# Ones multiplied on TensorE from the start, embedding products over more slots, and fills in place of identity turns

### What is the reference?

```python
def _derivative(q, p, drive, coupling, bias):
    i_couple = jnp.tanh(q) @ coupling.T
    dq = q - q ** 3 / 3.0 - p + drive + i_couple + bias
    dp = EPSILON * (q + ALPHA - BETA * p)
    return (dq, dp)
# _rk4_step: four derivatives in sequence, then q and p are clipped to +-20
# scan over 64 steps; coupling is (512, 512)
...
scale_shift = emb @ W_emb + b_emb            # emb: (128, 1, 512), W_emb: (512, 1024)
scale, shift = jnp.split(scale_shift, 2, axis=-1)
xn = _rms_norm(x, g_norm) * (1.0 + scale) + shift
qkv = xn @ W_qkv                             # 16 heads of 32
q, k = _rms_norm(q, g_q), _rms_norm(k, g_k)
attn = softmax(q @ k.T * d ** -0.5)
o = attn @ v
return o + o @ W_out
...
x = x + recurrence(cond, cond, x, coupling, bias)
x = x + attention(x, cond, W_emb, b_emb, g_norm, W_qkv, g_q, g_k, W_out)
```

### What was edited?

TensorE multiplies a tile of ones (128 x 128 with 128 x 512, float16) from the beginning: 20 products before the first column maximum is waited for, then 3, 3 and 2 between the waits for the next ones, 18 behind the product that spreads the maximum, and 2 behind each of the four groups of low coupling products in stage 0. Fills begin with stage 1, and the identity turns of stages 18 to 21 give way to fills. The embedding's 32 products, two a slot in slots 1 to 16 before, are spread: two a slot in slots 2 to 11 and one a slot in slots 12 to 23; the two steps that make the gain of them move from slots 17 and 18 to 25 and 26. VectorE's table of waits that were met long ago makes 105 such waits in place of 50.

```diff
--- before.py
+++ after.py
@@ -183,6 +183,7 @@
         q_limit, p_limit = scaled_factors[:, 2 * STAGES:2 * STAGES + 2], scaled_factors[:, 2 * STAGES + 2:2 * STAGES + 4]
 
 
+        warm = sb("warm", [P, N], F16)
         x_all = sb("x_all", [P, T, CB])
         cond_sb = sb("cond_sb", [P, C, B])
         q_first = sb("q_first", [P, CB])
@@ -268,7 +269,7 @@
         emb_done, emb_step, emb_ready = sem("emb_done"), sem("emb_step"), sem("emb_ready")
         wqkv_hi_ready, wqkv_lo_ready = sem("wqkv_hi_ready"), sem("wqkv_lo_ready")
         wout_hi_ready, wout_lo_ready = sem("wout_hi_ready"), sem("wout_lo_ready")
-        eps_col_ready = sem("eps_col_ready")
+        eps_col_ready, warm_ready = sem("eps_col_ready"), sem("warm_ready")
         gqk_ready, gqk_step = sem("gqk_ready"), sem("gqk_step")
 
 
@@ -307,7 +308,7 @@
         oT_hi_ready, oT_lo_ready, Y_ready, Y_copied, resid_ready, y_ready = (
             sem(n) for n in ("oT_hi_ready", "oT_lo_ready", "Y_ready", "Y_copied", "resid_ready", "y_ready"))
 
-        DVE_LINE_UP = [(17, 20), (48, 51), (77, 81), (92, 92), (107, 112), (129, 132), (140, 142), (150, 152), (173, 173), (191, 193), (198, 203), (216, 223), (233, 233), (254, 254)]
+        DVE_LINE_UP = [(7, 19), (12, 19), (29, 29), (34, 39), (49, 49), (56, 59), (67, 69), (74, 79), (92, 99), (109, 109), (115, 119), (127, 129), (134, 139), (152, 159), (169, 169), (175, 179), (187, 189), (199, 199), (205, 209), (212, 219), (227, 229), (234, 239)]
         ACT_LINE_UP = [(1, 3), (34, 35), (48, 51), (62, 92), (70, 72), (82, 84), (115, 116), (135, 148), (145, 148), (167, 180), (177, 180), (199, 212), (209, 212), (231, 244), (234, 244), (247, 253)]
 
         def line_up(eng, table, n):
@@ -393,7 +394,8 @@
         XG_AT, HI_AT, LO_AT = [5, 5], [6, 7], [6, 9]
         TURN_AT, ROW_SQ_AT, MEAN_AT, ROW_AT, RMS_AT = [6, 7, 8, 9], 14, 16, 18, 18
 
-        FILL_FROM, OPEN_AT, OPEN_TURNS, FILL_PIECE = 17, (18, 19, 20, 21), 4, 256
+        FILL_FROM, FILL_PIECE = 1, 256
+        WARM_LOAD, WARM_SCALE, WARM_LOW = [20, 3, 3, 2], 18, 2
         QKV_AT, WIDE_AT, MOVED_FROM = 10, (10, 11, 16, 17, 18, 20, 21, 22), 2
         PRODUCTS = 3 * C
         QK_COPY_AT, V_COPY_AT = [21, 22, 30, 31], [42, 43]
@@ -406,7 +408,8 @@
         DRIVE_AT, LASTS = [13, 15, 19, 29], KT_COPY_AT[1] + 1
 
 
-        EMB_AT, EMB_PER_SLOT, GS_AT, SHIFT_HI_AT, SHIFT_LO_AT, SHIFT_AT = 1, 2, [12, 17, 18], [14, 15, 16, 17], [15, 17, 19, 21], 18
+        EMB_SLOTS = [2 + j // 2 for j in range(20)] + [12 + j for j in range(12)]
+        GS_AT, SHIFT_HI_AT, SHIFT_LO_AT, SHIFT_AT = [12, 25, 26], [14, 15, 16, 17], [15, 17, 19, 21], 18
         SHIFT_COPY_AT = [29, 30, 34, 35, 42, 43]
 
         PIECE = 256
@@ -516,18 +519,16 @@
         def _(pe):
             def background(slot):
 
-                if EMB_AT <= slot < EMB_AT + 2 * C * C // EMB_PER_SLOT:
-
-                    if slot == EMB_AT:
+                for j in (j for j in range(2 * C * C) if EMB_SLOTS[j] == slot):
+                    if j == 0:
                         pe.wait_ge(wemb_in, 16)
-                    for j in range(EMB_PER_SLOT):
-                        chunk, k = divmod((slot - EMB_AT) * EMB_PER_SLOT + j, C)
-                        to = (ps_shift, ps_gain)[chunk // C][:, chunk % C, :]
-                        chunk = (chunk + C) % (2 * C)
-                        mm = pe.matmul(to, wemb_f32[:, k, chunk * P:(chunk + 1) * P], cond_sb[:, k, :],
-                                       start=(k == 0), stop=(k == C - 1))
-                        if k == C - 1:
-                            mm.then_inc(emb_done, 1)
+                    chunk, k = divmod(j, C)
+                    to = (ps_shift, ps_gain)[chunk // C][:, chunk % C, :]
+                    chunk = (chunk + C) % (2 * C)
+                    mm = pe.matmul(to, wemb_f32[:, k, chunk * P:(chunk + 1) * P], cond_sb[:, k, :],
+                                   start=(k == 0), stop=(k == C - 1))
+                    if k == C - 1:
+                        mm.then_inc(emb_done, 1)
                 for tile, i in [(-1, slot - SHIFT_AT + QKV_AT)] + at(slot):
                     if tile >= 0 and i in TURN_AT:
                         turn(tile, [c for c in range(C) if TURN_AT[c] == i])
@@ -603,6 +604,12 @@
                     if r == PRODUCTS - 1 and n1 == N:
                         mm.then_inc(qkv_done, 1)
 
+            def warm_up(count):
+
+
+                for _ in range(count):
+                    pe.matmul(psum[:, 6, :], warm[:, 0:P], warm[:, :], start=True, stop=True)
+
             def couple(n):
 
                 first, second = range(2), range(2, C)
@@ -634,7 +641,8 @@
                     for k in range(C):
                         pe.wait_ge(coup_lo_ready, k + 1)
                         products(coup_lo, tanh_first, [k], range(C))
-                if n >= FILL_FROM and n not in OPEN_AT and halves_at(n - 1) < 3:
+                        warm_up(WARM_LOW)
+                if n >= FILL_FROM and halves_at(n - 1) < 3:
                     pe.wait_ge(input_ready, 2 * n + 1)
                     fill(1)
                 pe.wait_ge(input_ready, 2 * n + 2)
@@ -643,10 +651,7 @@
                     mm = products(coup_lo, tanh_moved[t % 2], [k], range(C), after=(moved_ready, t))
                     if k == C - 1:
                         mm.then_inc(moved_used, 1)
-                if n in OPEN_AT:
-                    for _ in range(OPEN_TURNS):
-                        pe.transpose(psum[:, 7, 0:P], ident[:, :], ident[:, :])
-                elif n >= FILL_FROM:
+                if n >= FILL_FROM:
                     fill(2)
                 products(coup_hi, tanh_delta, first, first, after=(delta_ready, 2 * n + 1))
                 products(coup_hi, tanh_delta, first, second[:1])
@@ -664,8 +669,14 @@
                               start=True, stop=True, skip_group_check=True)
 
             pe.wait_ge(ones_ready, 1)
+            pe.wait_ge(warm_ready, 1)
+            for c, count in enumerate(WARM_LOAD):
+                if c:
+                    pe.wait_ge(max_ready1, c + 1)
+                warm_up(count)
             pe.wait_ge(max_ready1, C + 1)
             pe.matmul(psum[:, 7, 0:1], ones[:, :], coup_max[:, C:C + 1], start=True, stop=True).then_inc(max_spread, 1)
+            warm_up(WARM_SCALE)
             pe.wait_ge(ident_ready, 1)
             for n in range(INST):
                 couple(n)
@@ -1336,6 +1347,7 @@
                 for e in range(2):
                     o = dve.memset(half_rows[h * D:(h + 1) * D, e:e + 1], 1.0 if h % 2 == e else 0.0)
                 o.then_inc(half_rows_ready, 1)
+            dve.memset(warm[:, :], 1.0).then_inc(warm_ready, 1)
             find_scale()
             for n in range(INST):
                 (stage0, stage1, stage2, stage3)[n % STAGES](n // STAGES)
```

### What does the profiler show before the change?

One profiled execution on the slowest core, in us unless ns is written; L12 is line 12 of the kernel. 1 busy time (PEld: TensorE's weight loads), 2 busy tenths in 40 slices (PEclk: granted clock), 3 DMA queues, 4 the chain that ended last, 5 costly groups with the idle time before them and its releaser, 6 DMA issues.

```text
span 450.7 us, 23577 instructions; the slowest of 8 cores (447.7 to 450.7 us)
## 1 busy us (share of the span) xinstructions
PE 422.0 (94%) x7310; PEld 317.2 (70%) x7310; DVE 402.0 (89%) x2623; ACT 315.5 (70%) x1699; POOL 290.3 (64%) x620
## 2 busy tenths in 40 slices
PE   0399999999999999999999999999999999899995
PEld 0399777767777777777767776777676767678873
DVE  2899799999999999999999999999999995778860
ACT  1457576677878787978687778777886774866751
POOL 2438587448788778877777777777778674032443
PEclk9999999999999999999999999999999999999998
DMA  7990000010002000200110020002000201565431
GB/s 150 335 345 19 4 4 2 4 27 4 4 4 73 3 5 5 71 4 4 33 46 3 5 64 12 4 4 74 4 4 4 75 3 24 157 197 162 150 114 70
DMA packets 10500, 25.67 MB, mean 57 GB/s; under 512 B 1800, under 2 KB 1800, under 8 KB 9992
## 3 DMA queue, kind: packets, MB, share of 16 engines
q1 hardware_dynamic: 9800, 23.60, 17.1%
q10 hardware_dynamic: 576, 0.56, 0.5%
HBM read 15.64 MB, written 8.39 MB: 53 GB/s over the span
## 4 chain that ended last, share of the span: by engine, by line
PE 82%; DMA 4%; DVE 4%; POOL 2%; issue 2%; SPq 2%; ACT 1%; POOLq 0%; ACTq 0%; DVEq 0%
PE psum L613 29%; PE psum L625 18%; PE psum L601 17%; PE psum L745 5%; PE psum L527 3%; DMA cond_sb<-cond_T 3%; PE psum L620 2%; PE psum L722 2%; PE psum L564 1%; SPq L472 1%; PE psum L711 1%; PE psum L703 1%; DMA v_scratch<-v_row 1%; POOL head_rms L1466 1%; PE psum L648 1%
## 5 line engine op out<-in xcount | busy, mean ns | idle before, releaser
L613 PEld LDWEIGHTS psum<-tanh_delta,coup_hi 128*128 128x128 f16 x4096 | 121.1, 96 | 35.1 <-DVE tanh_delta L1208 12.8
L613 PE MATMUL psum<-tanh_delta,coup_hi 128*128 128x16 f16 x4096 | 143.7, 170 | 1.0 <-DVE tanh_delta L1208 0.7
L625 PE MATMUL psum<-coup_hi,ident 128*128 128x256 f16 x628 | 125.4, 270 | 0.6 <-DVE stage_out L1158 0.6
L915 ACT ACTIVATE tanh_f<-stage_out 128x32 f32<-128x32 f32 x384 | 67.1, 221 | 64.2 <-DVE stage_out L1158 62.7
L1456 POOL TENSOR_TENSOR pd_part<-p_part,drive 128x64 f32<-128x64 f32 x192 | 60.1, 326 | 43.5 <-ACT p_part L901 43.3
L1158 DVE TENSOR_TENSOR stage_out<-psum,known 128x32 f32<-128x32 f32 x512 | 74.6, 186 | 5.3 <-PE psum L613 3.0
L1182 DVE SCALAR_TENSOR_TENSOR psum<-stage_out,psum 128x64 f32<-128x64 f32 x320 | 70.5, 220 | 0.0
L625 PEld LDWEIGHTS psum<-coup_hi,ident 128*128 128x128 f16 x628 | 43.7, 96 | 33.5 <-issue 31.1
L613 PEld LDWEIGHTS psum<-tanh_moved,coup_lo 128*128 128x128 f16 x1000 | 46.9, 99 | 23.3 <-issue 16.7
L613 PE MATMUL psum<-tanh_moved,coup_lo 128*128 128x16 f16 x1000 | 61.6, 170 | 0.4 <-DVE stage_out L1158 0.3
L1208 DVE TENSOR_TENSOR tanh_delta<-tanh_f,psum 128x32 f16<-128x32 f32 x384 | 59.0, 187 | 0.7
(11 more groups left out here) (162 smaller groups left out, 894.9 us busy)
## 6 DMA issues: line engine op xcount, KB each, us to landing
v_scratch<-v_row SPq DMA_DIRECT2D x14, 256.0 KB
wqkv_f<-w_qkv SPq DMA_DIRECT2D x1, 3072.0 KB, 23.7
x_all<-v_scratch SPq DMA_DIRECT2D x6, 512.0 KB
x_all<-x_T SPq DMA_DIRECT2D x4, 512.0 KB, 24.9
wemb_f<-w_emb SPq DMA_DIRECT2D x1, 2048.0 KB, 15.3
x_scratch<-x_row SPq DMA_DIRECT2D x8, 256.0 KB
x_in<-x_scratch SPq DMA_DIRECT2D x8, 256.0 KB, 3.4
out<-wemb_f SPq DMA_DIRECT2D x8, 256.0 KB, 3.2
```

The costliest lines, as they stand in the source:

```text
L613: mm = pe.matmul(ps_chunk(chunk), w[:, k, chunk * P:(chunk + 1) * P], x[:, k, :], start=(anew and k == 0 and chunk % 2 == 0), stop=(k == C ...
L625: pe.matmul(ps_fill[:, 0:FILL_PIECE], ident_16[:, :], coup_hi[:, 0, 0:FILL_PIECE], start=False, stop=True, skip_group_check=True)
L915: act.activation(tanh_of(n)[:, half], stage_in(n)[:, half], ACT.Tanh, scale=to_q[s]).then_inc(tanh_f32_ready, 1)
```

### How long did it take before?

| what | value |
| --- | --- |
| time, median of 3 executions | 453.59 us (452.83 to 455.63) |
| profiled execution: its own time | 452.24 us |
| profiled execution: span of the slowest core | 450.7 us (cores: 447.7 to 450.7) |
| mean granted TensorE clock of that core | 0.997 |
| busy share PE, DVE, ACT, POOL | 94%, 89%, 70%, 64% |
| busy share of the weight loads (PEld) | 70% |
| share of the chain that ended last: PE, DMA, DVE | 82%, 4%, 4% |

### What happened to the run time?

New time over old: 1.0246, so slower.

The kernel after takes 464.16 us (median; 463.26 to 465.36) against 453.21 us before (452.11 to 455.63): a ratio of 1.0246, with a 95% interval from 1.0209 to 1.0283. It is slower, where 448.9 us was forecast. All eight cores lose alike (spans of 458.8 to 461.4 us), and all show a lower mean granted clock than before, 0.949 to 0.955 against 0.997 to 1.000.

A forecast was written before the change was run, and what follows sets the result against it. Bound: TensorE multiplying at its lower level (1.2 GHz) although the clock reads 1.00. Gains 3.8 + 1.0 - 0.4 = 4.4, plus 0.3 for the gain's wait leaving stage 17, about 4.7: 448.9 us, 8 in 10 between 446.0 and 453.5.

The forecast's parts named there:

- the fills hold the level: Stages 1 to 21: fills of 256 columns each keep TensorE at 2.4 GHz once the ones have raised it before 10.5 us.
- 3.8 us in stages 17 to 21: Stages 17 to 21, with the projection's products: at the high level 6.7 us in place of 10.5, so 3.8 gained.
- 1.0 us in stages 1 to 16: Stages 1 to 16: half-price embedding products against two or three fills gain 0.05 to 0.08 us a stage, together 1.0.
- The later stages' 1.33 us: Time per stage later, at the high level with the same projection, from VectorE making 30 sums of stages' halves in 20 us.
- a way to a slower time: Level falls again in stages 1 to 16: 2.0 us against 1.41, ten stages lose 6 us, 458 us; slower by over 1% 0.13.
- The start: Stage 0: the last pair of ones lies on the path, 0.4 us lost; delay of the maximum's spread, perhaps 0.2, hidden.
- VectorE's longer table of waits: VectorE: the list covers about 55 more stages, mostly hidden behind its pipeline; set at 0 with 1 us either way.

### Why was the prediction wrong?

The forecast was 448.9 us, 4.7 us faster; the kernel became 10.95 us slower (453.21 to 464.16 us, ratio 1.0246).

**The main cause.** The ones do bring TensorE to its upper level, but the early stages don't keep it. At 22 to 28 us, by core, the granted clock falls to 0.50 (1.2 GHz), and it is back only at 66 to 72 us. On one core stages with three fills and two embedding products took 1.31 to 1.36 us each before the fall and 2.05 us behind it. With 24 of the embedding's 32 products left out and three more fills in each early stage, the level held to 32.5 us or longer, so it is the make-up of the early stages that loses it. Two parts of the change make that long stretch expensive. They were undone one upon the other, in this order (the second alone was not), so the shares hold for this order:

- The fills in stages 1 to 16. At 1.2 GHz three of them cost 0.55 us of a stage in which TensorE already has no idle time, and a stage of two embedding products takes 2.05 us in place of 1.41. With the fills beginning at stage 17 again, and all else as changed, the kernel took 456.84 us: 7.3 us of the loss.
- The embedding's products in slots 12 to 23. Those in slots 18 to 23 stand among the projection's products; a stage there takes 2.27 us with one of them and 1.84 us without at the lower level, and the upper level returns later. With them back in slots 1 to 16 as well, it came back at 50 to 58 us in place of 60 to 66, and the kernel took 453.28 us (ratio to the kernel before 0.9991, from 0.9968 to 1.0014): the other 3.6 us, and nothing is left.

**The step that failed** is "the fills hold the level", on which both gains of the forecast rested, 3.8 us in stages 17 to 21 and 1.0 us in stages 1 to 16. It was taken from the later stages, which hold it, but those carry two or three halves of the projection beside the same fills; the early ones carry four short passes of the embedding in their place. The later stages' 1.33 us was then used for stages that weren't at their level. Measured by the starts of one product of each stage, as means of the cores, stages 1 to 16 lost 26.5 - 21.1 = 5.4 us instead. The forecast had 6.7 us for stages 17 to 21; they took 10.1 us, as against 10.4 before, and the six behind them, for which no change was forecast, 11.9 us against 8.0. Why the level falls on a TensorE that is busy all through is known only as far as these comparisons of stages go.

**What was right.** The forecast put a stage at the upper level at about 1.33 us, and while the level held such stages took 1.31 to 1.36 us. TensorE is slow in the early stages because of its level, although the clock column read 1.00 there: with the ones left out, the column again reads 1.00 and the 64-column product again takes 214 ns, against 189 ns later. The ones raise the level by the first stage: at 15.8 us stage 0's product of that shape takes 0.19 us, where it took 0.21 us in the kernel before, and at 19 us it takes 189 ns. The Trainium skill (TensorE: Matmul & The Clock Gate, Part 1: The HAM clock gate) says that "the default state is throttled, and activity releases the throttle"; the trace agrees, with 214 and 189 ns. The prediction also named a way to a slower time, in which the level falls again in stages 1 to 16: it put a stage with fills at the lower level at some 2.0 us, and it took 2.05. That way had the mechanism and named 458 us; it lacked the 3.9 us behind stage 21, and it counted ten such stages for 6 us where these stages lost 5.4 us, partly in stages of one product (1.63 us against 1.41). It was given a chance of 0.13 and deserved the larger one: nothing in the profile showed stages as light as these at the upper level.

**Smaller terms.** The start costs 0.7 us by the mean of the cores where 0.4 was set; the single run without ones has stage 1 at 20.0 us against 20.5 with them, but other kernels with the same ones have it at 20.1 to 20.9 us, so neither figure is sharp. Between stage 27 and the last, where VectorE's longer table of waits acts alone, the kernel is 0.2 us faster, inside the 1 us either way that was given. The tail behind the last stage is 1.3 us longer (83.2 against 81.9 us, means of cores), and was 82.1 us in the two kernels with the fills from stage 17 and 82.1 us with the ones left out; its cause is open.

**How much was there to win?** Some 1.5 us, not 4.7. The kernel with one to three more fills behind each early stage's products and the whole embedding took 465.43 us, but not on all cores: in its four executions 9 of 32 cores kept the upper level (mean granted clock of 0.997 or more, spans of 446.7 to 450.4 us, mean 448.7) and 23 lost it (0.939 to 0.963, 458.2 to 467.9 us). The cores of the kernel before had a mean of 450.2 us in the same comparison. So more fills can hold the level at the full amount of work and then win 450.2 - 448.7 = 1.5 us, but each execution had a core that lost it, and the slowest core is the kernel's time. That the 9 cores kept the level is read from clock and span together, as no trace of them was kept. With three quarters of the embedding left out and three more fills in each early stage, the kernel took 453.43 us, as before: 26 of its 80 cores, with a clock of 0.998 or more, had a mean span of 448.0 us against 449.9 before, and in its profiled execution stops of 1.4 to 3.1 us on seven cores, and the few microseconds at the lower level behind them, took the gain back. What would keep the level on every core wasn't found.

### What carries over to other kernels?

Filler work on TensorE pays only where it keeps the clock up; where the level falls in spite of it, each filler costs more on an engine that has no idle time (three of them 0.55 us here, against 0.33 us at the upper level). So read what the stage itself does, not the filler, when judging whether a stage keeps the level, and compare it with a stage that is known to keep it. Short products moved out of one stretch land in another: here they were put just where the clock would otherwise have come back. Don't trust a clock column of 1.00 from the start of a trace; the duration of one product that occurs in every stage tells the level. And look at every core of every execution: a median of 465 us hid that more than a quarter of the cores had done what the experiment was after.

### What did the runs show of the hardware?

- The level fell while TensorE was busy, with waits of at most 0.28 us ahead of it (core 4 of the kernel after), and stayed down for 41 to 44 us of unbroken work. In the kernel with a quarter of the embedding's products and more fills it was back 3.4 to 6.8 us after a fall.
- The granted clock reads 1.00 until its first recorded change, also where products take the durations of 1.2 GHz (214 ns for 64 columns, with the ones left out and in the kernel before).
- TensorE stood still 33 times for 0.3 to 3.1 us before 36 us, waiting for nothing that the profile names, most often in the kernels with more instructions in the early stages (23 of the 33) and never in the kernels before and after. 32 of the stops end 1.27 to 1.58 us behind the end of a 16 KB packet of the kind "instruction" on DMA queue q8, whatever their length, so they are waits for instructions. The Trainium skill (Runtime: NRT & Kernel Launch, Instruction fetch mechanics) says that an engine's sequencer fetches its instructions over a DMA queue of its own, in blocks of 16 KB; the trace agrees, with these packets. That the loading of the weights at the same time (DMA share of 0.8 to 1.0 in most of these windows) makes the packets late is not shown.
- The level outlives a single stop of 0.7 us (cores 1, 3, 5 and 7 of the kernel with more fills, at 25 us, fall only at 34 us or later) and, in the kernel with a quarter of the embedding's products, one of 1.1 us (core 1, at 25.6 us, falls at 35.2 us).
